# Context rows prepared by VectorE, maxima of the first stage placed anew, some low halves on GpSimd, first silu ahead of the averages

**Profile.** One profiled execution on the slowest core, in us unless ns is written; L12 is line 12 of the kernel. 1 busy time (PEld: TensorE's weight loads), 2 busy tenths in 40 slices (PEclk: granted clock), 3 DMA queues, 4 the chain that ended last, 5 costly groups with the idle time before them and its releaser, 6 DMA issues.

```text
span 565.7 us, 11570 instructions
## 1 busy us (share of the span) xinstructions
PE 503.5 (89%) x4669; PEld 324.3 (57%) x4669; DVE 430.7 (76%) x846; ACT 371.1 (66%) x717; POOL 119.1 (21%) x112
## 2 busy tenths in 40 slices
PE   4757787999999999999999999988989986769996
PEld 2523344666766666556667644556757753436664
DVE  4998688787876465998589699968875557897774
ACT  4757653778776675444899955677879954346553
POOL 1076898000000000000000000001000024336564
PEclk9889899999999999999999999999999997999999
DMA  8400000000090000000210000000019600009800
GB/s 300 80 5 0 1 1 1 2 2 1 2 186 7 1 1 1 2 2 1 67 30 2 1 1 0 1 1 2 1 48 217 139 1 0 1 24 207 191 1 19
DMA packets 20677, 21.95 MB, mean 39 GB/s; under 512 B 7980, under 2 KB 13584, under 8 KB 20624
## 3 DMA queue, kind: packets, MB, share of 16 engines
q1 hardware_dynamic: 19904, 20.82, 15.9%
q10 hardware_dynamic: 720, 0.39, 0.2%
HBM read 20.43 MB, written 0.79 MB: 37 GB/s over the span
## 4 chain that ended last, share of the span: by engine, by line
PE 63%; DVE 28%; ACT 4%; issue 2%; POOL 2%; DMA 1%; POOLq 0%; ACTq 0%; DVEq 0%
DVE mx L744 8%; PE acc L1207 6%; PE acc L1208 6%; PE acc L1209 6%; PE sco L1189 6%; PE sco L1191 6%; PE sco L1190 6%; DVE p_lo L740 5%; PE bk L1162 4%; DVE mx L681 4%; PE sco L1188 3%; DVE nrm L643 2%; PE sco L1353 2%; PE sco L1352 2%; PE sco L1354 2%
## 5 line engine op out<-in xcount | busy, mean ns | idle before, releaser
L740 DVE TENSOR_TENSOR p_lo<-p_f,p_hi 128x512 f16<-128x512 f32 (+1 forms) x204 | 143.2, 710 | 52.8 <-ACT p_f L534 52.0
L744 DVE TENSOR_REDUCE mx<-bk 128x1 f32<-128x512 f32 (+1 forms) x156 | 98.1, 664 | 16.8 <-PE bk L1162 15.6
L533 ACT ACTIVATE p_hi<-sco 128x512 f16<-128x512 f32 (+1 forms) x102 | 61.9, 607 | 47.5 <-PE sco L1191 46.1
L533 ACT ACTIVATE p_hi<-sco,ck 128x512 f16<-128x512 f32 (+1 forms) x102 | 70.9, 695 | 32.9 <-PE sco L1191 30.3
L1207 PE MATMUL acc<-h_val,p_hi 128*128 128x129 f16 (+1 forms) x408 | 74.5, 219 | 7.1 <-DVE p_lo L740 5.6
L1207 PE MATMUL acc<-c_val,p_hi 128*128 128x129 f16 (+1 forms) x408 | 74.5, 219 | 1.8 <-DVE p_lo L740 1.2
L1208 PE MATMUL acc<-c_val,p_hi 128*128 128x128 f16 (+1 forms) x408 | 74.5, 220 | 0.0
L1208 PE MATMUL acc<-h_val,p_hi 128*128 128x128 f16 (+1 forms) x408 | 74.4, 220 | 0.0
L1209 PE MATMUL acc<-c_val,p_lo 128*128 128x129 f16 (+1 forms) x408 | 74.4, 219 | 0.0
L1209 PE MATMUL acc<-h_val,p_lo 128*128 128x129 f16 (+1 forms) x408 | 74.3, 219 | 0.0
L368 POOL TENSOR_TENSOR p_lo<-p_f,p_hi 128x512 f16<-128x512 f32 x42 | 49.0, 1166 | 109.3 <-ACT p_hi L587 109.3
(11 more groups left out here) (269 smaller groups left out, 1202.9 us busy)
## 6 DMA issues: line engine op xcount, KB each, us to landing
ctx_nat<-in_ctx_dram SPq DMA_DIRECT2D x3, 768.0 KB, 7.2
ctx_nat<-cw_rows SPq DMA_DIRECT2D x2, 1024.0 KB, 14.1
h_val<-cw_rows SPq DMA_DIRECT2D x2, 1024.0 KB, 14.1
ctx_nat<-cw_rows SPq DMA_DIRECT2D x2, 512.0 KB, 5.7
c_val<-cw_rows SPq DMA_DIRECT2D x2, 512.0 KB, 18.4
h_val<-cw_rows SPq DMA_DIRECT2D x2, 512.0 KB, 6.9
h_key<-cw_rows SPq DMA_DIRECT2D x2, 512.0 KB, 19.5
ctx_nat<-in_ctx_dram SPq DMA_DIRECT2D x1, 896.0 KB, 11.0
```

What stands on the lines that cost most here:

```text
L533: nc.scalar.activation(p_hi[0:n, s, :], sco[0:n, s, :], ACT.Exp, scale=ATT_SCALE / PROD, bias=away)
L740: V.tensor_tensor(p_lo[0:n, s, :], p_f[0:n, s, :], p_hi[0:n, s, :], ALU.subtract).then_inc(sem("p_low"), 1)
L744: V.reduce_max(mx[:, j, g:g + 1], bank[:, 0:n], axis=AX.X).then_inc(sem("mx"), 1)
```

**Starting point.**

- time, median of 3 runs: 567.98 us (567.81 to 568.95)
- the profiled execution: 567.77 us, span 565.7 us
- busy, share of the span: PE 503.5 us (89%), DVE 430.7 (76%), ACT 371.1 (66%), POOL 119.1 (21%)
- busy in 85 to 100 us (first stage, two maxima a tile): PE 11.18, DVE 12.36, ACT 6.64, POOL 11.70 of 15 us
- busy in 125 to 160 us (first stage, one maximum): PE 35.00, DVE 27.63, ACT 26.47, POOL 0.24 of 35 us
- busy in 245 to 260 us (second stage, three maxima): PE 14.82, DVE 15.00, ACT 6.51, POOL 0.00 of 15 us

**Task.**

```python
x = x + tanh(g_xattn[0]) * attn0(layernorm(x), ctx)          # softmax(q k^T / sqrt(128)) v
x = x + tanh(g_ffn[0])   * cell_ffn(layernorm(x))
x = x + tanh(g_xattn[1]) * attn1(layernorm(x), ctx, mask)    # inside:
#   t = layernorm(text)*g + b;  a = (ctx - mean)/sqrt(var + eps)*g + b
#   w = softmax(where(mask == 0, -1e9, (t Wq + bq)(a Wk + bk)^T * scale)); layernorm(w v)
x = x + tanh(g_ffn[1])   * moe(layernorm(x))                 # 32 routed experts (top 6), anchors, shared
```

**Change tried.** The context rows of the second attention are no longer centred, scaled and shifted by GpSimd; GpSimd computes one scale and one shift for each row, and VectorE applies both in one operation a tile, in place, during the first stage. ScalarE's sums of squares take the mean as a bias. The blocks of maxima of the first stage are one a tile up to tile 43, with a second one in every third tile from 18 to 39. In the second and third stage GpSimd takes the low halves of tiles 25 to 42. The shift of the second half, some constants and the row preparation move to other places in the order, and the first silu of the experts is written ahead of the averages of the fourth stage.

```diff
@@ -197,14 +197,20 @@
         def y_bank(h):
             return bk[1 - h]
 
+        def pool_low(c):
+
+            own = [ph * NT + t for ph in (1, 2) for t in range(MX0 + 1, 43)]
+            return c in own, sum(m <= c for m in own)
+
         def mx_plan(ph, i):
 
-            if ph == 0 and i < 40:
+            if ph == 0 and i < 44:
+                more = range(18, 42, 3)
                 todo = [(i // 4, i % 4)]
-                if 1 <= i <= 12:
-                    e = i - 1
-                    todo.append((10 + e // 4, e % 4))
-                return i + min(max(i - 1, 0), 12), todo
+                if i in more:
+                    e = more.index(i)
+                    todo.append((11 + e // 4, e % 4))
+                return i + sum(m < i for m in more), todo
             if ph in (1, 2) and i >= MX0:
                 k = MXN * (i - MX0)
                 n = min(MXN, max(GRP * (NG + 1) - k, 0))
@@ -305,22 +311,8 @@
                 pool.wait_ge(sem("ln_var"), n + 1)
                 nc.gpsimd.tensor_tensor(lnrs[:, n, :], lnve[:, n, :], mhalf[:, 0:QT], ALU.pow).then_inc(sem("ln_inv"), 1)
 
-            def bc(i, t0, n):
-                return ck[:, i, bass.ds(t0, n)].unsqueeze(2).broadcast_to([128, n, D])
-
-            def centre(c):
-
-                lo, hi = CHUNKS[c]
-                hi = NT if c == 3 else hi
-                pool.wait_ge(sem("mean"), c + 1)
-                x = ctx_nat[:, lo:hi, :]
-                nc.gpsimd.tensor_tensor(x, x, bc(0, lo, hi - lo), ALU.add).then_inc(sem("centred"), 1)
-
             inv_root(0)
             inv_root(1)
-            for c in range(4):
-                centre(c)
-
             def column(c):
 
                 lo, hi = CHUNKS[c]
@@ -332,35 +324,39 @@
                 pool.wait_ge(sem("k_inv"), c + 1)
                 if c == 0:
                     pool.wait_ge(sem("w"), 1)
-                nc.gpsimd.tensor_tensor(ck[:, 3, lo:hi], ck[:, 2, lo:hi], ck[:, 5, lo:hi], ALU.mult).then_inc(sem("k_cols"), 1)
+                nc.gpsimd.tensor_tensor(ck[:, 3, lo:hi], ck[:, 2, lo:hi], ck[:, 5, lo:hi], ALU.mult).then_inc(sem("k_scale"), 1)
+                pool.wait_ge(sem("k_scale"), c + 1)
+                nc.gpsimd.tensor_tensor(ck[:, 4, lo:hi], ck[:, 3, lo:hi], ck[:, 0, lo:hi], ALU.mult).then_inc(sem("k_mean"), 1)
+                pool.wait_ge(sem("k_mean"), c + 1)
+                nc.gpsimd.tensor_tensor(ck[:, 4, lo:hi], ck[:, 4, lo:hi], ck[:, 6, lo:hi], ALU.add).then_inc(sem("k_cols"), 1)
                 pool.wait_ge(sem("k_cols"), c + 1)
-
-            def prep(g):
-
-                t0, n = g * GRP, min(GRP, NT - g * GRP)
-                x = ctx_nat[:, t0:t0 + n, :]
-                nc.gpsimd.tensor_tensor(x, x, bc(3, t0, n), ALU.mult).then_inc(sem("prep_mul"), 1)
-                pool.wait_ge(sem("prep_mul"), g + 1)
-                nc.gpsimd.tensor_tensor(x, x, bc(6, t0, n), ALU.add).then_inc(sem("prep_pool"), 1)
 
             for c in range(4):
                 column(c)
-            for g in range(NG + 1):
-                prep(g)
 
 
             pool.wait_ge(sem("prep_split"), NG + 1)
-            pool.wait_ge(sem("prep_pool"), NG + 1)
             nc.gpsimd.memset(ctx_nat[:, 20, ME:D], 0.0)
             nc.gpsimd.memset(ctx_nat[:, 41, ME:D], 0.0).then_inc(sem("stage_clr"), 1)
+            def low_p(c):
+                pool.wait_ge(sem("exps"), c + 1)
+                nc.gpsimd.tensor_tensor(p_lo[:, c % GRP, :], p_f[:, c % GRP, :], p_hi[:, c % GRP, :], ALU.subtract).then_inc(
+                    sem("p_low_pool"), 1)
+
             inv_root(2)
             inv_root(3)
+            for t in range(MX0 + 1, 43):
+                low_p(NT + t)
 
             pool.wait_ge(sem("pv_done"), 2 * NT)
             nc.gpsimd.memset(stage[2][ME:D, 20, :], 0.0).then_inc(sem("down_clr"), 1)
             pool.wait_ge(sem("down_clr"), 1)
-            for n in range(4, 8):
-                inv_root(n)
+            inv_root(4)
+            inv_root(5)
+            for t in range(MX0 + 1, 43):
+                low_p(2 * NT + t)
+            inv_root(6)
+            inv_root(7)
 
             def low(c):
                 s = c % GRP
@@ -405,9 +401,9 @@
             def spread(c):
 
                 lo, hi = CHUNKS[c]
-                act.wait_ge(sem("centred"), c + 1)
+                act.wait_ge(sem("mean"), c + 1)
                 for t in range(lo, NT if c == 3 else hi):
-                    last = nc.scalar.activation(junk[:, t, :], ctx_nat[:, t, :], ACT.Square,
+                    last = nc.scalar.activation(junk[:, t, :], ctx_nat[:, t, :], ACT.Square, bias=ck[:, 0, t:t + 1],
                                                 accum_out=ck[:, 1, t:t + 1])
                 last.then_inc(sem("spread"), 1)
 
@@ -536,7 +532,7 @@
             def prep_split(g):
 
                 t0, n = g * GRP, min(GRP, NT - g * GRP)
-                act.wait_ge(sem("prep_pool"), g + 1)
+                act.wait_ge(sem("prep_rows"), g + 1)
                 nc.scalar.copy(h_val[:, t0:t0 + n, C_F:C_F + D], ctx_nat[:, t0:t0 + n, :]).then_inc(sem("h_hi"), 1)
 
             def prep_out(g):
@@ -557,11 +553,11 @@
                 for i in range(NT):
                     exps(ph, i)
                     if ph == 0:
-                        if i % 3 == 2 and i // 3 <= NG:
-                            prep_split(i // 3)
-                        if i % 3 == 0 and 0 <= i // 3 - 2 <= NG:
+                        if i % 3 == 0 and 0 <= i // 3 - 1 <= NG:
+                            prep_split(i // 3 - 1)
+                        if i % 3 == 1 and 0 <= i // 3 - 2 <= NG:
                             prep_out(i // 3 - 2)
-                        if i == 47:
+                        if i == 49:
                             shift(1)
                     elif ph < 3:
                         mid(ph - 1, i)
@@ -595,8 +591,8 @@
                 last.then_inc(sem("o_nrm"), 1)
 
             def moe():
+                silu(0)
                 averages()
-                silu(0)
                 for c in range(1, MOE_C):
                     silu(c)
                     if c == 1:
@@ -718,9 +714,10 @@
 
             def consts(part):
 
-                if part == 0:
+                if part == 3:
                     dve.wait_ge(sem("in_u"), 16 * 13)
                     dve.wait_ge(sem("tg"), 1)
+                if part == 0:
                     link(V.tensor_tensor(scr[:, 0:3, :], us[:, :, :], over(avg[:, 3, :], 3), ALU.mult))
                 elif part == 1:
                     link(V.reduce_sum(bcols[:, 0:3], scr[:, 0:3, :], axis=AX.X))
@@ -742,6 +739,14 @@
             def max_g(c, g, j, bank, n=512):
                 dve.wait_ge(sem("mx_ps"), c + 1)
                 V.reduce_max(mx[:, j, g:g + 1], bank[:, 0:n], axis=AX.X).then_inc(sem("mx"), 1)
+
+            def prep_rows(g):
+
+                c = sum(g >= hi for _, hi in GROUPS)
+                dve.wait_ge(sem("k_cols"), c + 1)
+                for t in range(g * GRP, min(NT, g * GRP + GRP)):
+                    last = V.tensor_scalar(ctx_nat[:, t, :], ctx_nat[:, t, :], ck[:, 3, t:t + 1], ck[:, 4, t:t + 1], ALU.mult, ALU.add)
+                last.then_inc(sem("prep_rows"), 1)
 
             def prep_low(g):
 
@@ -780,7 +785,7 @@
             def main(ph):
                 for i in range(NT):
                     c = NT * ph + i
-                    if c + 1 < 4 * NT:
+                    if c + 1 < 4 * NT and not pool_low(c + 1)[0]:
                         low_p(c + 1)
                     if i == 0 and ph:
                         averages(ph - 1)
@@ -788,14 +793,18 @@
                     for m, (g, j) in enumerate(todo):
                         max_g(k + m, g, j, b6 if ph == 0 else bk[(k + m) % 2], 512 if g < NG else TAILW)
                     if ph == 0:
-                        if i % 3 == 0 and 0 <= i // 3 - 1 <= NG:
-                            prep_low(i // 3 - 1)
-                        if i == 40:
+                        if i % 3 == 0 and i // 3 <= NG:
+                            prep_rows(i // 3)
+                        if i % 3 == 2 and i // 3 <= NG:
+                            prep_low(i // 3)
+                        if i in (42, 43):
+                            consts(i - 39)
+                        elif i == 44:
                             shift(1, 0)
-                        if i == 45:
+                        elif i == 47:
                             shift(1, 1)
-                        elif i > 45:
-                            consts(i - 46)
+                        elif i > 47:
+                            consts(i - 48)
                     elif ph < 3:
                         mid(ph - 1, i)
                         if ph == 2 and 0 <= i - SPLIT0 < 21:
@@ -1194,7 +1203,11 @@
 
                 c = NT * ph + t
                 s, n = c % GRP, REST if t == FULL else D
-                pe.wait_ge(sem("p_low"), c + 1)
+                mine, n_pool = pool_low(c)
+                if mine:
```

(7 more changed lines are left out.)

**After the run.** Run time went down by 3.7%.

The changed kernel takes 547.5 us (median of 4 runs, 546.67 to 548.39); the kernel before took 568.47 us in the same comparison (median of 4, 567.81 to 569.16). The ratio is 0.9629, 95% interval 0.9609 to 0.9649. The profiled execution has a span of 545.6 us, against 565.7.

What follows compares the result with a forecast made beforehand. VectorE was taken as the path ahead of the first stage and the bound in tiles with three maxima, two-maxima tiles as crawling. Savings of 4 + 3 + 3.6 + 7.3 + 1 = 19 took 568 to 549 us, 542 to 557 in 8 of 10.

Steps and rivals of the forecast that it cites:

- the tiles with three maxima: Second and third stage: GpSimd takes VectorE's low halves (0.60 us a tile); over 17 tiles 3.6 and 7.3 us saved.
- the first stage: First stage: about 7 and 3 us gained in early tiles, 6 given back from tile 18, 1.5 at the end; about 3.
- the experts: Start of the experts: the earlier silu shortens it by about 1 us.
- The start: Ahead of the first stage: without GpSimd's centring, VectorE's normalising falls from 5.24 to 1.13 us; about 4 us come off.
- 10 less 6 less 1.5: First stage: about 7 and some 3 us gained, 6 given back from tile 18, about 1.5 more at the end.
- The gain up to tile 16: First stage, tiles with two maxima crawl: about 7 us go from tiles 4 to 19, some 3 in tiles 1 to 3.
- The loss from tile 18: First stage: added maxima make VectorE and TensorE overflow, 0.7 us in each of eight groups, 6 us given back.
- The shift that waits for ScalarE at the end: End of the first stage: the second half's shift waits for ScalarE's last exponentials, about 1.5 us more.
- TensorE then bounds: Tiles with three maxima: without VectorE's low halves, TensorE's work sets 2.19 us a tile in the second stage, 1.97 in the third.
- The way to the other side: First stage: saturated VectorE stalls TensorE in all 42 tiles by 0.4 us, GpSimd slows the maxima: 571 us; slower 0.03.

**Why the prediction was right in sum, and where its steps missed.**

The prediction was 549 us, faster by 19; the time is 547.5, faster by 21.0 in the medians and by 20.1 in the two profiles. That the total holds is in part luck: two terms that were too large (the tiles with three maxima, in two stages) met two that were too small (the first stage and the experts).

**Main cause.** For a good part of the first three stages the pace was set by VectorE's chain of low halves, maxima and waits for a bank, and taking work out of that chain gave most of the gain. The low halves on GpSimd gave 7.2 us (2.3 in the second stage, 4.9 in the third; put back on VectorE, both stages returned to within 0.05 us of their old lengths, and the kernel took 555.9 us). Spreading the first stage's second maxima gave 5.7 us (placed as before, that stage went from 101.30 to 106.98 us, and the kernel took 554.3). The rest is smaller. Taking the rows off GpSimd gave 3 to 4 us ahead of the first stage and 0.6 in it (put back, 551.7 us). The silu ahead of the averages gave about 2 us (put back, 549.4). Some 1 us more in the profiled execution goes with TensorE's clock. Each part was undone alone; of the first stage's 7.1 us some 0.8 fall to neither of its two parts by themselves.

**The start: 4 us forecast, 3 to 4 measured.** The step was that normalising the second half of the queries would fall from 5.24 to 1.13 us once GpSimd stopped centring. It did (1.02 us in the run without the bias, where it lies on the path). The two profiles show only 2.2 us between their first exponentials, 63.84 and 61.66, but the later kernel's first maximum also came 2 us later. Kernels whose first maxima fall together differ by 4.0 and 2.9 us (65.68 with the rows on GpSimd, 61.66 and 62.77 without) and 3.1 us (63.84 before, 60.79 in the changed kernel with the silu late). The step left out is that the path then moves to ScalarE: its 51 sums of squares now take the mean as a bias from memory and come every 0.385 us (4.61 us for twelve) where they came every 0.293. With the rows off GpSimd and no bias the first exponential came at 60.25 us, 5.4 before the kernel with the rows on GpSimd, which has no bias either. So the change took off more than the forecast's 4 us, and the bias seems to take 1.4 of it back; two kernels with the same start differ by 1.1, and the total of the run without the bias (546.7 us) does not confirm it.

**The first stage: 3 us forecast, 7.1 measured.** This is the term that was mis-sized most; its parts in the forecast, 10 less 6 less 1.5, give 2.5. The gain up to tile 16 was put at 10 us and is 12.3: the transposes there came 45.7 us after the first exponential before, and 33.4 after (31.5 to tile 15 and a tile of 1.9). Ahead of the transposes of tile 4 about 5 us had been lost, not 3. The loss from tile 18 was put at 6 us and is 4.6 (50.19 us for 24 tiles instead of 45.59), since a round with an added maximum takes 0.7 us more, as forecast, only at first (6.41 us) and later 0.4 (6.15). VectorE's row operations are 51, not 52, and take 0.26 us each, not 0.28. The shift that waits for ScalarE at the end was put at 1.5 us and costs about 0.6.

The forecast left open why tiles with two maxima crawl (about 3 us each, where one with a single maximum takes 1.91). The runs show that the second maximum is needed for it: with GpSimd busy and low halves at 1125 ns, one maximum a tile runs at 5.73 us for three tiles; with GpSimd quiet and low halves at 685 ns, two maxima on one bank crawl nearly as before, and cost 10.9 of the 12.3 us up to there. But the round trip over the bank is not all of it. It fills VectorE's chain, and then whatever else VectorE does counts. In the kernel before, that was the low half slowed by GpSimd, which the chain of waits shows at 1.45 us, where others take 0.60:

```profile
85.34 0.67 DVE h_val L750
86.01 1.45 DVE p_lo L740
87.46 0.61 DVE mx L744
88.12 0.39 PE bk L1162
88.51 0.45 PE bk L1221 x8
```

In the run with two maxima and GpSimd quiet it was the row operations, 1.02 us in a round of three tiles of 8.76. A low half, two maxima and the round trip between them alone take 2.38 us a tile there, 7.14 for three against TensorE's 5.73. So a kernel with neither slow low halves nor row operations is estimated to crawl too, if less; no run shows it.

The forecast let the added maxima from tile 18 overflow VectorE and TensorE, because VectorE has the rows as well. The rows are not needed for that loss: with them back on GpSimd, which had finished by 102.4 us, the 24 tiles took as long (49.82 us).

GpSimd does slow VectorE, then, and one maximum a tile hides it. The Trainium skill's page "SBUF — State Buffer", section "SBUF: two separate sides", says that GpSimd shares a pair of ports with VectorE, which one instruction holds to its end: a VectorE operation in a two-port mode, or one with two SBUF inputs against a GpSimd operation that reads SBUF. The traces agree for the second kind: low halves, with two such inputs, went from 685 to 1125 ns, while reductions from PSUM stayed at 684 to 685. The four normalising operations read one such tensor each and went from 1.02 to 5.24 us; in which mode they ran no run here shows.

**Tiles with three maxima: 3.6 and 7.3 us forecast, 2.3 and 5.0 measured.** The mechanism held: VectorE's 1.80 + 0.60 us was the bound, and GpSimd took the 0.60 at 1.16 us a tile without slowing the maxima. The step that failed is "TensorE then bounds", with 2.19 and 1.97 us a tile. The pitches are 2.26 and 2.07. In the third stage VectorE remains in the loop: three reductions (1.90 us together) and 0.17 of waiting for the next block make the 2.07, while TensorE waits 0.10 us of it for the bank that VectorE frees (two blocks take 0.53 instead of 0.43). In the second stage TensorE's third block takes 0.06 us longer. The price was summed from TensorE's own work, and the hand-over of two banks was put at nothing. The 17 tiles were also too many: 2.3 and 5.0 us are 16 and 15 tiles at these pitches.

**The experts: 1 us forecast, 3.6 in the profiles.** The order is worth about 2: the table load (1.28 us) and the first silu (0.60) moved into time in which ScalarE waited. The rest goes with TensorE's granted clock after a rest of some 3 us: half for 6.8 us in the profile before, 3.4 after. Two kernels with the same order of instructions there as the changed one showed 6.8 us, so this part cannot be credited to the change.

**The way to the other side**, TensorE stalled in all 42 tiles and the maxima slowed by GpSimd (571 us), did not come: up to tile 15 TensorE kept its 5.73 us, and the maxima took 665 ns on average, against 664.

**What to carry to other kernels.**

Where a producer and a consumer share one buffer, look for steps with a second item: here it put a round trip on the consumer's chain, and everything else the consumer did then counted, though VectorE idled 0.48 us at each refill. Spread the items one a step before moving work between engines. When work leaves the bounding engine, price the new pitch from the hand-over loop (reduce, free, refill) and not from the next engine's work alone, which was 0.06 and 0.10 us short here. Cut each trace at stage starts: stages that repeat to 0.05 us show an effect of 0.6 us in one trace, while the start and the clock need a comparison of like with like.

**What was not expected of the hardware.**

A bias read from memory made each of ScalarE's 128-column squares 0.092 us dearer: their pitch went from 0.293 to 0.385 us. The Trainium skill's page "ScalarE: Activation LUTs", section "What ACT_TABLE_LOAD costs", puts an operand of one value a partition at about 93 ns, and these traces agree with it.

After a rest of some 3 us and the same instructions, TensorE stayed at half its clock for about 3.4 us in three kernels and about 6.8 us in two (and 6.8 in the two with the silu late). The difference goes with about 1 us of the experts' time, and its cause stays open.
